# Reordering attention's score units, and moving rotation, normalise and weight-maximum work between engines

### Which function is being tuned?

```python
def _layernorm(x, axis=-1, eps=1e-05):
    m = jnp.mean(x, axis=axis, keepdims=True)
    v = jnp.var(x, axis=axis, keepdims=True)
    return (x - m) / jnp.sqrt(v + eps)
# L0_attn: 16 heads of 16
        qkv = (x @ w_qkv).reshape(Bc, Lc, 3, H, HD)
        q, k, v = (qkv[:, :, 0], qkv[:, :, 1], qkv[:, :, 2])
        q = rope(jnp.transpose(q, (0, 2, 1, 3)), Lc)      # x * cos + x_rot * sin
        k = rope(jnp.transpose(k, (0, 2, 1, 3)), Lc)
        att = jnp.einsum('bhqd,bhkd->bhqk', q, k) * scale
        att = jax.nn.softmax(att, axis=-1)
        out = jnp.einsum('bhqk,bhkd->bhqd', att, v)
        return out @ w_proj
# L0_ffn: two ternary-weight matmuls (256 -> 1024 -> 256) with an exact gelu between
# L1_attn: rotated q and k, causal decay mask in place of softmax, group norm, silu gate, w_proj
# L1_ffn: scores = x @ gate_w.T + gate_b; argmax picks a row of a table, or keeps x
    x = x + 0.5 * _L0_ffn_ref(_layernorm(x, axis=-1), ...)
    x = x + _L0_attn_ref(_layernorm(x, axis=-1), L0_attn_w_qkv, L0_attn_w_proj)
    x = x + 0.5 * _L0_ffn_ref(_layernorm(x, axis=-1), ...)
    x = x + 0.5 * _L1_ffn_ref(_layernorm(x, axis=-1), ...)
    x = x + _L1_attn_ref(_layernorm(x, axis=-1), ...)
    x = x + 0.5 * _L1_ffn_ref(_layernorm(x, axis=-1), ...)
    return x
```

### Which lines change?

In attend, each of a batch's 8 units is now followed by half of a `values` step (one key tile), and `values` and the turned heads alternate between PSUM banks 6 and 7. The copies of heads on ScalarE and the maxima and divisions on VectorE are reordered to match. In both project stages, the sum of the rotation goes from GpSimd to VectorE, normalise goes from VectorE to ScalarE (as x * rstd + shift, with a small shift made on VectorE), and the products get SBUF of their own, so that the waits on `low_done` at the start of attend and retain go. The largest weight is spread by a matmul with ones and a reduce on VectorE in place of GpSimd's all-reduce, and that work moves to batches 5 and 6 of the ffn stages. The reordering of the weights goes from ScalarE (batch 7) to GpSimd (batches 5 and 6). The parts of the gate's bias go from VectorE in output 0 to GpSimd in attend. ffn's TensorE loop is unrolled by two, and its wait for all of x at the start of ffn 1 goes. Batch 0's values in project 0 use PSUM bank 7, so the wait for x moves from batch 0 to batch 1.

```diff
...
-        turn1 = part(work, 0, [2, 2, KT, T])
-        turn2 = [part(work, 12288 - 4096 * p, [2, KT, T]) for p in range(2)]
-
-        gbraw = part(stacks, 0, [NS])
-        gbrest = part(stacks, 4096, [NS])
-        gbhi = part(stacks, 8192, [3, NS], BF16)
+        turn1 = sb("turn1", [P, 2, 2, KT, T])
+        turn2 = sb("turn2", [P, 2, KT, T])
@@ -487,11 +490,14 @@
                     if q == 1:
                         m.then_inc(y_done, 1)
-                if r == 1:
-
-                    pe.wait_ge(x_ready, u * NB + START)
+                def spread_max():
+
+                    pe.wait_ge(maxed, r + 1)
+                    nc.tensor.matmul(bank(7)[:, 0:P], ones[:], diagonal[:], start=True, stop=True).then_inc(spread, 1)
                 def step(b, p, h):
+                    if isinstance(b, int) and b == 6:
+                        spread_max()
                     if present(b):
                         up(b, p)
                     if preceding(b):
@@ -502,7 +508,7 @@
                         turn_next("ffn", r)
                     if preceding(b):
                         down(b - 1, 1 - p, 1)
-                pipeline(pe, step)
+                pipeline_by_two(pe, step)
             def first_half(b, f, i, base):
@@ -517,7 +523,7 @@
             def project(r):
                 l = NORM_OF["project", r]
-                pe.wait_ge(reordered, r + 1)
+                pe.wait_ge(reordered, KT * (r + 1))
                 if r == 1:
                     pe.wait_ge(in_wg, 16)
                     pe.wait_ge(values_centred, 1)
@@ -556,10 +562,10 @@
                     if present(b):
                         heads(b, p, 0)
                         if r == 0:
-                            if b == 0:
+                            if b == 1:
                                 pe.wait_ge(x_ready, NB + START)
-                            tokens(wqkv, 2 * D, b, p)
+                            tokens(wqkv, 2 * D, b, p, 7 if b == 0 else 5)
                         else:
                             tokens(wqkv, 2 * D, b * 2 + NB, p)
                     if following(b):
@@ -570,36 +576,45 @@
                             tokens(wg, 0, b * 2 + (NB + 1), p)
                 unrolled(step)
-            def turn_heads(b, p, r, tile_of=range(TT)):
+            def turn_heads(b, p, r, j):
                 n = b + r * NB
-                pe.wait_ge(o_kept, n * QUADS + QUADS)
+                if r == 0:
+                    pe.wait_ge(o_kept, n * QUADS + QUADS + (1 if j == 1 and b + 1 < NB else 0))
+                    to = bank(7 - j)
+                else:
+                    pe.wait_ge(o_kept, n * QUADS + QUADS)
+                    wait(pe, heads_kept, b * 2 + j)
+                    to = bank(7)
+                for q in range(QUADS):
+                    m = nc.tensor.transpose(to[:, q * P:(q + 1) * P], oT[:, p, q, j * P:(j + 1) * P], ident[:])
+                m.then_inc(o_turned, 1)
+
+            def values(b, p, q, r, tile_of=range(TT)):
+
+                n = b + r * NB
                 for j in tile_of:
-                    if r == 0:
-                        if j == 0:
-                            pe.wait_ge(mT_ready, b + 2 if following(b) else NB)
-                        wait(pe, normed, b * 2 + j)
-                    else:
-                        wait(pe, heads_kept, b * 2 + j)
-                    for q in range(QUADS):
-                        m = nc.tensor.transpose(bank(7)[:, q * P:(q + 1) * P], oT[:, p, q, j * P:(j + 1) * P], ident[:])
-                    m.then_inc(o_turned, 1)
-
-            def values(b, p, q, r):
-
-                n = b + r * NB
-                pe.wait_ge(vaug_ready, n + 1)
...
+                        elif q < 3:
+                            wait(pe, o_kept, b * QUADS + (q - 1))
+                            if b > 0 and q > 0:
+                                wait(pe, normed, b * 2 + (q - 2))
+                        else:
+                            pe.wait_ge(mT_ready, min(b + 2, NB))
                     if r == 0:
                         pe.wait_ge(exp_done, b * 8 + (2 * q + j + 1))
+                    to = bank(6 + (q % 2 if r == 0 else 0))
                     for g in range(4):
                         h = 8 * (g // 2) + 2 * q + g % 2 if r == 0 else 4 * q + g
                         cols = slice(0, T) if r == 0 or j == 0 else slice(P, T)
                         rhs = probs[:, q % 2, j, g, 0:(T if r == 0 or j == 0 else P)]
-                        m = nc.tensor.matmul(bank(6)[32 * g:32 * g + 32, cols], vaug[:, p, j, h, :], rhs,
+                        m = nc.tensor.matmul(to[32 * g:32 * g + 32, cols], vaug[:, p, j, h, :], rhs,
                                              start=(j == 0), stop=(j == TT - 1), tile_position=(0, 32 * g))
-                m.then_inc(pv_done, 1)
+                    if j == TT - 1:
+                        m.then_inc(pv_done, 1)
             def turn_out(b, p, r):
@@ -616,7 +631,7 @@
                     pe.wait_ge(m_ready, b + 1)
                     wait(pe, mT_ready, b)
-                    wait_apart(pe, normed, b * 2 - 2)
+                    wait(pe, o_kept, b * QUADS - 2)
                     for j in range(TT):
                         m = nc.tensor.transpose(bank(7).bitcast(BF16)[:, j * P:(j + 1) * P],
@@ -671,32 +686,20 @@
                         less_max(p, q, j, 1)
                         less_max(p, q, j, 3).then_inc(st_done, 1)
-                    if present(b):
-                        unit(0)
-                    if preceding(b):
-
-                        values(b - 1, 1 - p, 3, 0)
-                    if not present(b):
-                        turn_out(0, 0, 0)
-                    if present(b):
-                        unit(1)
-                        unit(2)
-                    if preceding(b):
-                        turn_heads(b - 1, 1 - p, 0, (0,))
-                    if present(b):
-                        values(b, p, 0, 0)
-                        unit(3)
-                        unit(4)
-                    if preceding(b):
-                        turn_heads(b - 1, 1 - p, 0, (1,))
-                    if present(b):
-                        values(b, p, 1, 0)
-                        unit(5)
-                        unit(6)
-                        values(b, p, 2, 0)
-                        if following(b):
+                    for u in range(8):
+                        if present(b):
+                            unit(u)
+                            if u >= 2:
+                                values(b, p, (u - 2) // 2, 0, (u % 2,))
+                        if preceding(b):
+                            if u < 2:
+                                values(b - 1, 1 - p, 3, 0, (u,))
+                            elif u in (3, 5):
+                                turn_heads(b - 1, 1 - p, 0, (u - 3) // 2)
+                        if u == 1 and not present(b):
+                            turn_out(0, 0, 0)
+                        if u == 6 and following(b):
                             turn_max(b + 1, 1 - p)
-                        unit(7)
                 unrolled(step)
             def retain():
@@ -758,7 +763,7 @@
                         pe.wait_ge(x_ready, b + (u * NB - 1) + START)
                         for j in range(TT):
                             for k in range(KT):
-                                m = nc.tensor.matmul(bank(1 + p, TT, D)[:, j, :], xT[:, p, k, j * P:(j + 1) * P],
+                                m = nc.tensor.matmul(bank((6, 1)[r] + p, TT, D)[:, j, :], xT[:, p, k, j * P:(j + 1) * P],
                                                      wproj[:, k, :], start=(k == 0), stop=(k == KT - 1))
                         m.then_inc(out_done, 1)
@@ -846,20 +851,7 @@
                     fs = slice(FT // 2 * half, FT // 2 * (half + 1))
                     nc.scalar.activation(hh[:, p, fs, :], hf[:, p, fs, :], ACT.Copy, scale=sc(H_SCALE)).then_inc(hh_done, 1)
-                def reorder():
-
-                    act.wait_ge((in_att, in_att1)[r], 16 * 3)
-                    for k in range(KT):
-                        for which in range(2):
-                            for c in range(KT):
-                                m = nc.scalar.activation(wqk[:, k, which, c].rearrange("p (e i g) -> p e i g", e=2, g=PAIRS),
-                                                         wqkv[:, k, which * D + c:(which + 1) * D:KT].rearrange(
-                                                             "p (e g i) -> p e i g", e=2, g=PAIRS), ACT.Copy)
-                    m.then_inc(reordered, 1)
-
@@ -893,9 +886,19 @@
                     nc.scalar.activation(ropes[:, b % ROPE_BUFS, :, 1:3, :], turn1[:, b % 2].rearrange("q w c t -> q c w t"),
                                          ACT.Copy).then_inc(high_done, 1)
+                def normalise(b, p):
+                    n = b + l * NB
+                    act.wait_ge(shift_step, 2 * (b - 1 + r * (NB - 2)))
+
+                    act.wait_ge(turned, n - 1)
```

(118 more changed lines are left out.)

47 lines of the change are left out of this document (13 added, 34 removed).

### Where does the old version spend its time?

One profiled execution on the slowest core, in us unless ns is written; L12 is line 12 of the kernel. 1 busy time (PEld: TensorE's weight loads), 2 busy tenths in 40 slices (PEclk: granted clock), 3 DMA queues, 4 the chain that ended last, 5 costly groups with the idle time before them and its releaser, 6 DMA issues.

```text
span 692.7 us, 13018 instructions
## 1 busy us (share of the span) xinstructions
PE 555.3 (80%) x4500; PEld 398.0 (57%) x4500; DVE 496.2 (72%) x1120; ACT 329.6 (48%) x548; POOL 239.2 (35%) x210
## 2 busy tenths in 40 slices
PE   2689867886888888787599898978996999878883
PEld 1478746663444444465478765567884666566551
DVE  4988557887767776327668589967763579966995
ACT  4567802321766566732667724432334346522542
POOL 1233104566000000000223037625664065662772
PEclk9899989997899999999989999989997589999997
DMA  8500001545000000002200001112446000010223
GB/s 294 175 0 0 1 0 33 140 133 159 25 1 2 1 1 2 1 23 67 92 1 0 0 4 43 45 32 61 123 137 166 2 2 2 2 37 1 70 75 99
DMA packets 41840, 35.58 MB, mean 51 GB/s; under 512 B 3392, under 2 KB 38592, under 8 KB 41792
## 3 DMA queue, kind: packets, MB, share of 16 engines
q1 hardware_dynamic: 40256, 30.75, 14.8%
q0 software_dynamic: 1536, 4.20, 2.1%
HBM read 16.06 MB, written 2.10 MB: 26 GB/s over the span
## 4 chain that ended last, share of the span: by engine, by line
PE 32%; DVE 32%; issue 18%; POOL 8%; ACT 7%; DVEq 1%; DMA 1%; SPq 0%; POOLq 0%; ACTq 0%
DVE turned_x L1214 7%; PE ps L600 6%; DVE mx L1301 6%; PE ps L470 3%; POOL ropes L1651 3%; PE ps L513 3%; PE ps L761 3%; DVE found L1500 3%; PE ps L585 3%; POOL rstd L1597 3%; PE ps L711 2%; PE ps L534 2%; PE ps L440 2%; PE ps L485 2%; DVE top L1492 2%
## 5 line engine op out<-in xcount | busy, mean ns | idle before, releaser
L1597 POOL TENSOR_TENSOR rstd<-ve,powers 128x2 f32<-128x2 f32 x48 | 36.2, 753 | 217.7 <-DVE ve L1206 203.2
L933 ACT ACTIVATE work<-ps,small 128x1024 f32<-128x1024 f32 x64 | 71.1, 1114 | 40.3 <-PE ps L636 40.2
L1301 DVE TENSOR_REDUCE mx<-ps 128x2 f32<-128x512 f32 x128 | 80.6, 683 | 13.2 <-PE ps L513 12.6
L470 PE MATMUL ps<-late 128*128 128x256 f16 x512 | 67.3, 296 | 22.5 <-DVE late L1234 21.6
L600 PE MATMUL ps<-work,vaug 128*32 128x256 f32 (+1 forms) x1024 | 69.1, 391 | 11.2 <-DVE work L1403 5.6
L470 PEld LDWEIGHTS ps<-late 128*128 128x128 f16 x512 | 52.8, 106 | 35.7 <-issue 22.1
L440 PE MATMUL ps<-ident,turned_x 128*128 128x128 f32 x192 | 32.0, 292 | 46.9 <-DVE turned_x L1214 33.4
L1214 DVE TENSOR_SCALAR turned_x<-x,mv,rstd 128x256 f32<-128x256 f32 (+1 forms) x72 | 55.1, 805 | 20.0 <-POOL rstd L1597 20.0
L839 ACT ACTIVATE stacks<-ps,b1s 128x256 f32<-128x256 f32 x128 | 51.5, 468 | 36.0 <-PE ps L470 35.5
L1243 DVE SCALAR_TENSOR_TENSOR stacks<-stacks,small 128x1024 f16<-128x1024 f32 x32 | 48.5, 1515 | 25.6 <-ACT stacks L847 25.6
L485 PE MATMUL ps<-late,stacks 128*128 128x256 f16 x512 | 61.9, 276 | 5.8 <-DVE x L1252 5.8
(11 more groups left out here) (133 smaller groups left out, 1150.4 us busy)
## 6 DMA issues: line engine op xcount, KB each, us to landing
stacks<-ropes SPq DMA_DIRECT2D x128, 128.0 KB, 2.4
table<-in_c_tables SPq DMA_DIRECT2D x4, 512.0 KB, 7.8
out_x<-x SPq DMA_DIRECT2D x8, 256.0 KB, 2.2
x<-in_L_attn_x SPq DMA_DIRECT2D x1, 1792.0 KB, 12.7
wqkv<-in_L_attn_w_qkv SPq DMA_DIRECT2D x2, 768.0 KB, 7.0
stacks<-in_w1T SPq DMA_DIRECT2D x1, 1024.0 KB, 5.1
stacks<-in_w2T SPq DMA_DIRECT2D x1, 1024.0 KB, 6.5
vouts<-in_gatewT SPq DMA_DIRECT2D x1, 626.0 KB, 7.4
```

The source lines that it names most:

```text
L470: m = nc.tensor.matmul(bank(1 + q, 2, T)[:, f2, :], w1q[:, k, ft * P:(ft + 1) * P], xx[:, p, k, :], start=(i == 0), stop=(i == 2 * KT - 1))
L933: nc.scalar.activation(probs[:, q % 2, j], ps[:, 2 + 2 * j:4 + 2 * j, :].rearrange("p a (b n) -> p (a b) n", b=2), ACT.Exp, scale=sc(S_SCA ...
L1301: V.tensor_reduce(mx[:, p, j, 8 * e + pair:8 * e + pair + 2], bank(base + e, 2, T), AX.X, ALU.max).then_inc(max_done, 1)
L1597: G.tensor_tensor(rstd[:, p, :], ve[:, p, :], powers[:], ALU.pow).then_inc(rstd_ready, 1)
```

### How long did it take before?

| | before |
|---|---|
| time, median of 3 runs | 693.2 us (687.03 to 693.45) |
| the profiled execution, its time | 694.54 us |
| its span in the trace | 692.7 us |
| PE (TensorE matmul) busy | 555.3 us, 80% |
| DVE (VectorE) busy | 496.2 us, 72% |
| ACT (ScalarE) busy | 329.6 us, 48% |
| POOL (GpSimd) busy | 239.2 us, 35% |
| chain that ended last, by engine | PE 32%, DVE 32%, issue 18%, POOL 8%, ACT 7% |
| mean granted TensorE clock | 0.934 of full |

### What did the forecast say?

Single chains across engines, not one full engine, were taken to bound the kernel where the change acts. Gains of 8 + 2 + 7 + 4 + 2 + 4 + 6 + 1 = 34 us, less 4, gave 693 - 34 + 4 = 663 us (645 to 679).

### What happened to the run time?

Change in run time: -4.1%.

The changed kernel takes 662.21 us (median of 4 runs, 660.62 to 666.42) where the kernel before takes 693.33 us; the ratio is 0.959, with a 95% interval of 0.9506 to 0.9673. The forecast was 663 us. The profiled execution took 662.5 us, its span is 660.7 us. A median here is over all executions, and a ratio and its interval leave out those over 1.5% above the fastest of their kernel. The total hides where the time came from, so the two traces are laid side by side first. A stretch runs from the start of the first to the start of the last instruction of a kind, or between two such starts.

A forecast was written before the change was run, and what follows sets the result against it.

The forecast's parts named there:

- Attend, forecast 6 us: In attend, TensorE and VectorE wait for each other around the values blocks; finer interleaving saves 6 us over some 105 us.
- a third of TensorE's idle time: In attend, the share of TensorE's 2.56 us idle that finer interleaving should win back: 0.86 us in 14.
- Project 0's loop, forecast 8 us: In project 0, moving normalise and sum opens the 7.94 us loop; TensorE bounds at 6.6 us, six steps save 8 us.
- The start of project 0, forecast 7 us: At project 0's start, VectorE stands from 92.53 for the all-reduce and tables; early setup saves about 7 us.
- 2 us for taking the reordering of the weights off ScalarE in ffn 0: In ffn 0, ScalarE's reordering lies on the chain with two groups; taking it off saves 2 us.
- ffn 1, forecast 4 us: In ffn 1, taking off ScalarE's reordering saves 2 us and losing the late table scaling 2 us more.
- Project 1, forecast 2 us: In project 1, a fourth TensorE group makes a batch an estimated 7.6 us, saving 2 us.
- Retain's start, forecast 4 us: After project 1, retain's masks wait for the last low part; a faster sum and own buffers save about 4 us.
- The gate's bias off VectorE, forecast 1 us: Taking the gate's bias off VectorE gives 1 us.
- The 4 us taken off for collisions: Over the whole kernel, 4 us subtracted from the 34 us of gains for new collisions.
- strongest way to slower: Project 0: VectorE takes sum and maxima; half-unit order makes TensorE wait for each exp, 3 us in 8 batches; 702 us.

### Why was the prediction right in its total and wrong in its terms?

The forecast was 663 us, from a sum of 34 us of gains less 4 us for collisions; measured were 662.21 us. The total held by luck, because errors of opposite sign met. **The main cause of the measured outcome is attend's new order**: put alone into the kernel before, it took the time from 693.39 to 675.27 us, and the stretch from first to last exp from 121.4 to 103.7 us; in the whole change that stretch is 105.0 us, 16.4 of the 32.0 us that the span lost.

- **Attend, forecast 6 us: measured 16.4.** The mechanism (finer interleaving ends the waits around the blocks of matmuls with the values) was right, the size was not. The step that failed is "a third of TensorE's idle time", taken as 0.86 us of a window of 14 us, with no reason for the third. A batch took 16.26 us with TensorE idle for 2.66, and went to 13.88 us: the idle time fell by 1.61 us, three fifths of it, and 0.77 us of TensorE's busy time went as well, with the same matmuls. So one engine's idle time was too small a base for what could be won. With the values in whole blocks again and all else of the order kept, the stretch was 113.6 us: the halves are worth 8.6 us. With each `values` step made to wait until ScalarE has copied the one before it, as if they had one bank, it was 106.6 us: that is worth 1.6 us. If the two do not overlap, the other 6.2 us belong to the rest of the order and are not taken apart.
- **Project 0's loop, forecast 8 us: measured 1.2 between the first and the last rotation multiply, and 0.5 up to the first exp.** The prediction had normalise, at 2.75 us for a pair of instructions, on the path, and said that TensorE bounds once it is moved to ScalarE. Both steps failed. The 2.75 us were mostly not work: the pair took 0.73 us where GpSimd was idle, and in the loop one of its two instructions ran beside GpSimd's sum of 2.34 us and took 2.42. Moving normalise and the sum away left VectorE a product of 128x2 numbers, and this one is held in their place: it waits 0.8 us for GpSimd's root (the power that normalise needs) and then takes 2.00 us beside GpSimd's low part (the rotated values less their float16 part) of 2.12 us. So a batch went only from 7.94 to 7.68 us, and VectorE bounds, not TensorE. TensorE itself, further ahead than before, met the first stack (the operand that DMAs put together for batch 0's scores) before it had landed, stood for 4.24 us and then ran at a lower granted clock (0.63 over 8 us). With that wait one batch later the first exp started at the same 173.0 us. With the small product on GpSimd beside the later wait, a batch took 5.62 to 6.4 us on TensorE, the multiplies' stretch 41.3 us in place of 51.8, and the kernel 657.25 us. So the forecast of 6.6 us a batch was close to what TensorE can do, and wrong of this kernel. That the hold in the kernel before was of the same kind is read from its trace in all six batches; no run tested it there.
- **The start of project 0, forecast 7 us for the earlier setup and 2 us for taking the reordering of the weights off ScalarE in ffn 0: measured 0.8.** The step that failed is that the early setup costs nobody a wait: the matmul that replaces the all-reduce stands first in TensorE's step 6, and VectorE makes its input at the end of its own step 5. TensorE stood for 5.21 us and its next 32 matmuls took 5.37 us, not 3.67. With that matmul moved to the end of the step, project 0's first multiply came 8.7 us earlier, with the 0.8 us 9.5 in all, where 9 were forecast. So the gain was there, and the place of one instruction ate it; its two terms were not taken apart.
- **ffn 1, forecast 4 us for the reordering and for its late table scaling: measured 3.0.** The same wait sits there. With the matmul moved, ffn 1 took 70.5 us in place of 76.9. Both stages together took the kernel from 662.2 to 648.4 us.
- **Project 1, forecast 2 us: measured 3.1.** TensorE's four groups and a turn bound, at 7.35 us a batch (448.55 to 455.90), not the 7.6 estimated. No early scores are made there, so no stack is waited for. The way from ffn 1 to its first multiply got 1.3 us longer, which no term had.
- **Retain's start, forecast 4 us: measured 4.7.** The first mask follows the last multiply by 3.5 us in place of 8.2, as it no longer waits for the last low part. The mechanism held.
- **The gate's bias off VectorE, forecast 1 us.** From the last exp to the last add of output 0 the kernel won 4.3 us. Attend's order alone gave 2.7 of them and left the adds 18.7 us apart from first to last; in the whole change they are 16.8 us apart, not 18.5. So at most 1.7 us are the bias's, together with the other PSUM banks of output 0; its own share was not measured.
- **The 4 us taken off for collisions** were not enough: the wait for the largest weight cost 8.7 + 6.4 = 15.1 us (11.5 to 15.4 between single traces), and project 0's waits 8.4 us up to the first exp (66.3 to 57.9 us from its first multiply), some 20 to 24 us together, in each case measured by taking them away. What hid this were the 10.4 us that attend gave over its forecast, the 4.3 us of output 0 where 1 was forecast, and ffn 1, which without the wait gives 9.4 us and not 4.

Of the strongest way to slower, one half came and one did not. VectorE, with the sum and the maxima on it, does bound project 0, at 7.68 us a batch. But the half-unit order does not make TensorE wait for each exp: in attend its weight loads waited for ScalarE for 2.3 us in 80.

### What carries over to other kernels?

When a dependent instruction is moved to another engine's in-order stream, ask what that engine does in the meantime: a matmul whose input is made at the end of VectorE's step belongs at the end of TensorE's step, not at its start (13.8 us between the medians here). An instruction that takes several times its usual time is a wait in disguise: moving it away helps only if nothing is left in its place (normalise at 2.75 us in place of 0.73 before the change, a product at 2.00 in place of 0.15 after it). Where one engine feeds another in small pieces through two buffers, cut long blocks of the feeder to the consumer's piece (8.6 us here). A total that agrees with a forecast says nothing of its terms: lay the stages of both traces side by side before believing the reasons.

### What did the runs show of the hardware?

A VectorE product of 128x2 numbers, with both inputs in SBUF, took 2.00 us when it started 0.14 us behind a GpSimd instruction of 2.12 us, against 0.15 us alone. A VectorE normalise of 128x256 numbers, from SBUF to SBUF, took 2.42 us when it started 0.06 us behind a GpSimd sum of 2.34 us, against 0.40 us alone. VectorE's multiply with one input in PSUM kept its 1.22 us in the kernel before also when it started at 131.00, 0.18 us behind GpSimd's low part. An idle time of 4 to 5 us on TensorE cost another 1.7 to 3 us behind it: 32 matmuls took 5.37 us in place of 3.67 after 5.21 us, and two groups of eight 3.71 and 2.72 us in place of 1.73 each after 4.24 us. In retain, whose first microseconds wait for stacks, the kernel after had granted clocks of 0.61 and 0.59 in two stretches of 15 us, and the kernel with the late matmul 0.60, 0.50 and 0.65 in three, and took 75.1 and 79.9 us for the same work; with attend's order alone put into the kernel before it took 68.6 us.
